# A three-layer cross network: the second operand of each group taken in two column parts, and the next group's first chunk moved

**Profiler page.** The page is one execution under the profiler, slowest core; times in us unless marked ns, Lnnn a source line. Parts: engine busy times, 40 slices in busy tenths (PEclk is TensorE's granted clock), DMA queues, the critical chain, the costliest instruction groups (busy, mean ns, idle before and its releaser), DMA issues.

```text
span 660.1 us, 11975 instructions
## 1 busy us (share of the span) xinstructions
PE 625.4 (95%) x2825; PEld 494.2 (75%) x2825; DVE 531.9 (81%) x1198; ACT 500.6 (76%) x1601; POOL 491.0 (74%) x462
## 2 busy tenths in 40 slices
PE   0499799999999999999999999999999999999998
PEld 0167577777879777787879787887879787887767
DVE  1568868988884898989994898989994898989950
ACT  2257768988874798988884798988884798988951
POOL 6758898988888888988888888988888868350000
PEclk9999989999999999999999999999999999999999
DMA  6656440403113040403123040403123040000000
GB/s 213 151 154 215 127 129 4 130 4 79 56 32 104 10 125 3 131 3 97 37 46 89 9 126 3 129 5 89 45 43 91 7 125 2 0 1 0 1 0 1
DMA packets 57087, 43.20 MB, mean 65 GB/s; under 512 B 37269, under 2 KB 40202, under 8 KB 56901
## 3 DMA queue, kind: packets, MB, share of 16 engines
q1 hardware_dynamic: 51467, 40.54, 21.0%
q0 software_dynamic: 5120, 1.29, 2.6%
q10 hardware_dynamic: 442, 0.80, 0.4%
HBM read 40.67 MB, written 1.94 MB: 65 GB/s over the span
## 4 chain that ended last, share of the span: by engine, by line
PE 80%; POOL 12%; issue 4%; DMA 1%; ACTq 1%; DVE 0%; ACT 0%; SPq 0%; POOLq 0%
PE bank L540 19%; PE bank L542 18%; PE bank L541 18%; POOL emb L385 6%; PE g_ps L563 5%; PE g_ps L553 4%; POOL pairs L257 3%; PE x_ps L495 3%; PE x_ps L501 3%; PE x_ps L502 3%; PE x_ps L503 3%; POOL pair_low L424 2%; POOL pair_high L422 1%; PE turn_ps L480 1%; DMA emb<-in_tables,ids_all 1%
## 5 line engine op out<-in xcount | busy, mean ns | idle before, releaser
L698 ACT ACTIVATE terms<-bank,x_tokens 128x128 f32<-128x128 f32 x1472 | 459.6, 510 | 104.4 <-PE bank L542 94.6
L540 PE MATMUL bank<-w_high,x_high 128*128 128x512 f32 (+1 forms) x640 | 274.8, 429 | 1.1 <-DVE x_low L833 1.0
L870 DVE SCALAR_TENSOR_TENSOR chain<-bank,x_tokens,chain 128x128 f32<-128x128 f32 x768 | 218.8, 343 | 37.9 <-PE bank L542 36.5
L542 PE MATMUL bank<-w_high,x_low 128*128 128x512 f32 (+1 forms) x640 | 249.2, 389 | 0.0
L541 PE MATMUL bank<-w_low,x_high 128*128 128x512 f32 (+1 forms) x640 | 248.9, 389 | 0.0
L849 DVE TENSOR_REDUCE x<-terms 128x64 f32<-128x1600 f32 x128 | 231.5, 1809 | 0.4
L540 PEld LDWEIGHTS bank<-w_high,x_high 128*128 128x128 f32 x640 | 120.6, 188 | 35.4 <-issue 5.9
L541 PEld LDWEIGHTS bank<-w_low,x_high 128*128 128x128 f32 x640 | 120.8, 189 | 30.4 <-issue 4.1
L542 PEld LDWEIGHTS bank<-w_high,x_low 128*128 128x128 f32 x640 | 120.2, 188 | 26.0
L385 POOL DMA_INDIRECT emb<-in_tables,ids_block x120 | 115.3, 961 | 31.0 <-issue 27.8
L257 POOL TENSOR_TENSOR pairs<-pairs,firsts 117x512 f32<-117x512 f32 x90 | 116.9, 1300 | 6.3 <-DMA pairs<-x_scratch 5.4
(11 more groups left out here) (61 smaller groups left out, 340.1 us busy)
## 6 DMA issues: line engine op xcount, KB each, us to landing
pairs<-x_scratch SPq DMA_DIRECT2D x93, 234.0 KB
firsts<-x_scratch SPq DMA_DIRECT2D x16, 234.0 KB
w<-in_w SPq DMA_DIRECT2D x4, 624.0 KB, 8.6
fields_twice<-x_scratch SPq DMA_DIRECT2D x32, 78.0 KB
w<-in_w SPq DMA_DIRECT2D x1, 2496.0 KB, 11.3
pairs<-x_scratch SPq DMA_DIRECT2D x31, 78.0 KB
emb<-in_tables,ids_block POOLq DMA_INDIRECT x120, 2.4
x_scratch<-emb SPq DMA_DIRECT2D x16, 72.0 KB, 2.3
```

Of the source, the lines that this page charges most:

```text
L540: nc.tensor.matmul(ps, high, w1_high[:, ws], start=True, stop=False)
L542: nc.tensor.matmul(ps, low, w1_high[:, ws], start=False, stop=True).then_inc(s_y, 1)
L698: ins = nc.scalar.activation(terms[t % 2][:, :, ACT_FIELDS.index(i)], bank[k % RING][:, S * r:S * (r + 1)], ACT.Copy, scale=x0_tokens[t // ...
L870: ins = nc.vector.scalar_tensor_tensor(sums, block_ps, x0_i, b1_row[:, :] if step == 0 else v, ALU.mult, ALU.add)
```

**Timings so far.**

- median of 3 runs: 662.0 us (661.7 to 663.52)
- profiled execution, its own time: 661.89 us
- its span in the trace: 660.1 us
- PE busy: 625.4 us (95%)
- DVE busy: 531.9 us (81%)
- ACT busy: 500.6 us (76%)
- POOL busy: 491.0 us (74%)
- mean granted TensorE clock: 0.995
- chain that ended last: PE 80%, POOL 12%, issue 4%, the rest 1% or less each

**Task.**

```python
def _cin_forward(x, weights, biases):          # x: 512 rows, 39 fields, 16 coordinates
    x0 = xk = x
    for idx, s in enumerate([128, 128, 128]):
        fk = [39, 128, 128][idx]
        w = weights[idx].reshape(39, fk, s)
        out = einsum('bid,bjd,ijs->bsd', x0, xk, w) + biases[idx][None, :, None]
        outs.append(out)
        xk = out
    return sum(concatenate(outs[1:], axis=1), axis=-1)

e = stack([tbl_f[ids[:, f]] for f in range(39)], axis=1)     # embeddings
z = _cin_forward(e, ...)
h = relu(concatenate([z, dense_ctx], axis=1) @ W_top1 + b_top1)
y = relu(h @ W_top2 + b_top2) @ W_top3
```

**Patch.** x1 of every group is written in two parts: columns 0 to 127 (the first tile's) where the whole was written before, in tile 3 of the group ahead, and columns 128 to 511 in the group's own tile 0, on ACT after its first bank (bank 1) and on DVE after its second bank (bank 2) and the piece of the sum that follows it. Before, only group 0 was split so. TensorE's first tile waits for the first part, its second tile for the rest. The next group's first chunk, which overwrites x1_ps, moves from behind bank 4 of tile 0 to behind bank 8.

```diff
-LAYER0_AT = ((0, 4), (1, 3), (1, 8), (2, 3), (2, 6), (3, 1), (3, 3))
+LAYER0_AT = ((0, 8), (1, 3), (1, 8), (2, 3), (2, 6), (3, 1), (3, 3))
 X1_HIGH_AT = (3, 2)
 X1_LOW_AT = (3, 2)
+X1_HIGH_REST_AT = (0, 0)
+X1_LOW_REST_AT = (0, 1)
...
-                if isinstance(n, int) and u == 0:
-                    pe.wait_ge(s_fhigh, 1)
-                    pe.wait_ge(s_flow, 1)
-                elif t % GROUP_TILES == 0 or isinstance(n, int) and u == 1:
-                    q = n * GROUPS + t // GROUP_TILES
+                q = n * GROUPS + t // GROUP_TILES
+                if t % GROUP_TILES == 0:
+                    pe.wait_ge(s_fhigh, q + 1)
+                    pe.wait_ge(s_flow, q + 1)
+                elif t % GROUP_TILES == 1:
                     pe.wait_ge(s_x1h, q + 1)
                     pe.wait_ge(s_x1l, q + 1)
...
             def take_x1_high(n, g):
                 act.wait_ge(s_chunk, (n * GROUPS + (g + 1)) * CHUNKS)
-                x1_columns(g, slice(0, GROUP)).then_inc(s_x1h, 1)
+                x1_columns(g, slice(0, TILE)).then_inc(s_fhigh, 1)
+
+            def take_x1_high_rest(n, g):
+                act.wait_ge(s_flow, n * GROUPS + (g + 1))
+                x1_columns(g, slice(TILE, GROUP)).then_inc(s_x1h, 1)
...
+                    if (tile, q) == X1_HIGH_REST_AT and t > 0:
+                        take_x1_high_rest(*group_of(n, g))
...
             def take_x1_low(n, g):
+                dve.wait_ge(s_fhigh, n * GROUPS + (g + 1))
+                x1_columns(g, slice(0, TILE)).then_inc(s_flow, 1)
+
+            def take_x1_low_rest(n, g):
                 dve.wait_ge(s_x1h, n * GROUPS + (g + 1))
-                x1_columns(g, slice(0, GROUP)).then_inc(s_x1l, 1)
+                x1_columns(g, slice(TILE, GROUP)).then_inc(s_x1l, 1)
...
                     if (tile, at) == X1_LOW_AT and ahead:
                         take_x1_low(*group_of(n, g + 1))
+                    if (tile, at) == X1_LOW_REST_AT and t > 0:
+                        take_x1_low_rest(*group_of(n, g))
```

More of the change, by code:

```diff
@@ L746, in _ @@
             take_tokens(0, 0)
[L748 to L751, removed]
+            take_x1_high(0, 0)
+            take_x1_high_rest(0, 0)
             def take_z1(n):
@@ L896, in _ @@
                 .then_inc(s_spread, 1)
[L897 to L900, removed]
+            take_x1_low(0, 0)
+            take_x1_low_rest(0, 0)
             def tile_work(n, t, ahead):
```

**Estimate beforehand.** PE was taken to set the end from about 193 us, POOL working without a pause before. Ten first chunks losing some 12 to 13 us, less 2 us at the start, made about 11 us more: 673 us, range 668 to 677.

**Effect.** Run time went up by 1.9%.

The changed kernel takes 675.36 us (673.98 to 675.57), the kernel before 662.0 us: a ratio of 1.019, with a 95% interval of 1.0177 to 1.0203: slower, clear of noise; whether by 2% the interval leaves open. The profiled execution took 674.05 us, with a span of 672.2 us, 12.1 us more than before.

What follows compares the result with a forecast made beforehand.

Steps and rivals of the forecast that it cites:

- The bound: Whole kernel: from about 193 us PE runs without a gap and sets the end; before, POOL works without a pause.
- the new wait: Next group's first chunk, tile 0, waits for DVE's rest of x1_low: 1.2 to 1.3 us in groups 6 to 15.
- The sum: Whole kernel: some 12 to 13 us lost in ten groups against 2 us gained early, about 11 us more.
- The signal and the restart: At the first chunk in tile 0, after x1_ps is free: raises PE's loss from 1.0 to about 1.2 to 1.3 us.
- The start: Chunks of groups 2 and 5, waiting 4.3 and 1.2 us for POOL: four banks go ahead, gain counted as 2 us.
- The other side: Tile 0: DVE reaches the rest of x1_low before PE ends bank 8, giving 659 us; chance of faster 0.06.
- the 2.8 us of the start: Before 192.5 us: four banks' matmuls ahead of chunks that wait for POOL, at most 2.8 us gained.

**Why the prediction was right, and which steps were off.**

**Main cause.** In tile 0 of thirteen of the sixteen groups, PE stops until VectorE has written the rest of x1_low, since the next group's first chunk of layer 0 overwrites the PSUM tile that it is read from. VectorE reaches that instruction only behind its second piece of the previous tile's sum: in the changed kernel it ends at 311.93 us, and the chunk, due at 311.24, starts at 312.14. With only this one instruction put ahead of that piece, the kernel takes 663.56 us instead of 675.36, against 662.0 us before. That is the shown cause of 11.8 of the 13.4 us.

**The bound and the new wait: right.** The prediction said that PE sets the end from about 193 us on, that its first tile wasn't waiting for x1_low, so that an earlier first part could bring nothing there, and that the chunk would now wait for VectorE. Forecast per group were 1.2 to 1.3 us in ten groups, 12 to 13 us; measured are 12.55 us in ten groups. VectorE's rest of x1_low was sized at 0.62 us and took 0.60 to 0.61.

**How the 1.25 us is made up: partly missed.** The prediction had PE arrive at the chunk unhindered and stop once. PE stops twice: moving the chunk away brings banks 5 to 8 forward by 1.14 us, and bank 7 then waits for the PSUM bank that VectorE is still emptying. In the kernel before with only the chunk moved, and x1 written whole as before, this stop remains, and costs 0.30 us per group; that kernel takes 662.97 us. The sum still came out, because the chunk's start is set by VectorE's end, whichever way PE loses the time before it. The signal and the restart, put at 0.2 to 0.3 us, are 0.2 us from VectorE's end to the weight load (311.93 to 312.13) and 0.11 us more between the first two matmuls (0.34 instead of 0.23 us). The Trainium skill, "Perfetto Trace Analysis", in the section "Per-instruction lifecycle: what the profiler-reported window actually captures", says that the propagation of a semaphore falls outside the reported window of an instruction; this trace agrees, with those 0.2 us in no instruction's record and the wait labelled "issue" in six of the ten groups.

**The start: too hopeful, and helped by luck.** The prediction counted 2 us of gain where PE waits for POOL early on, and ten chunks with the new wait. Measured is a gain of 0.99 us up to group 5. Between the x1_low of groups 1 and 2, the stretch in which group 2's chunk waits for POOL, the change gained 2.7 us (41.58 to 38.92 us). In the two other kernels with the later chunk this stretch gained only about 1 us: it takes 40.67 us with the chunk moved alone, and 40.53 us with the rest of x1_low put ahead. PE's timeline at the chunk of tile 3, first in the changed kernel, then in the one with the rest put ahead, shows the difference:

```profile
106.79 0.50 PE L503 MATMUL x_ps<-pair_high,w_high 117*128 117x512 f32 x1 [0.28 <-POOL pair_low L426]
107.13 0.40 PE L504 MATMUL x_ps<-pair_high,w_low 117*128 117x512 f32 x1
```

```profile
106.88 0.80 PE L503 MATMUL x_ps<-pair_high,w_high 117*128 117x512 f32 x1 [1.90 <-POOL pair_low L426]
107.47 0.63 PE L504 MATMUL x_ps<-pair_high,w_low 117*128 117x512 f32 x1
```

POOL sets this chunk's start in both. In the second kernel PE has waited 1.90 us for it, the clock is then granted at 0.50 and 0.67 (107 to 111 us), and from here to the x1_low it takes 7.86 instead of 6.30 us. In the changed kernel the clock was low some 20 us earlier (0.59 and 0.56 at 85 to 89 us), ahead of a chunk that had to wait for POOL anyhow, so it cost next to nothing. No step of the prediction foresaw these 1.6 us. The next group lost 1.45 us (34.96 to 36.41): its chunk hadn't been waiting for POOL, so it was an eleventh one with the full new wait. Where POOL had been late, in the next two groups, the new wait took the old one's place (+0.28 and -0.26 us).

**The tail: not counted.** From group 15's x1_low to the end there are 0.5 us more, and 0.6 us in the kernel with the rest put ahead, none in that with the chunk moved alone; so it goes with the split. Group 15 has no next group, so no chunk holds PE up in its tile 0, while VectorE has one instruction more to do there. PE runs into it in tile 1, where bank 7 waits for the bank that VectorE empties, first before, then in the changed kernel:

```profile
612.68 0.39 PE L542 MATMUL bank<-w_high,x_low 128*128 128x512 f32 x1
613.07 0.50 PE L540 MATMUL bank<-w_high,x_high 128*128 128x512 f32 x1
```

```profile
624.33 0.39 PE L544 MATMUL bank<-w_high,x_low 128*128 128x512 f32 x1
625.26 0.50 PE L542 MATMUL bank<-w_high,x_high 128*128 128x512 f32 x1 [0.55 <-DVE chain L880]
```

Bank 7 is due 0.23 us after the row ahead of it: it starts 0.16 us late before and 0.70 us late now.

**The sum.** In the profiled executions the parts are -0.99, +12.55 and +0.5 us, 12.1 us in all, where the prediction had -2 and +12 to 13 us, about 11 in all. The ten groups carry the forecast; the start was 1 us too hopeful even with the lucky 1.6 us in it.

**The other side.** The prediction's way to a faster kernel was that VectorE gets there in time and the 2.8 us of the start remain. With the rest put ahead VectorE does get there in time, and the start gains 2.1 us from group 1 to group 5 (157.98 to 155.90 us); the wait at bank 7 (2.7 us in ten groups) and the tail (0.6 us) take more than that. So even this kernel is a little slower than before, 1.0027 (1.0016 to 1.0037).

**What stays open.** The medians differ by 13.4 us, the two profiled executions by 12.2 us; the changed kernel's five times lie at 674.0 and at 675.4 to 675.6 us, and no trace of the longer ones is there to tell why. Their mean granted clock doesn't tell: it is 0.997 in the run of 674.05 us and in all three longer ones.

**What to carry to other kernels.**

Splitting an instruction so that its first part is ready sooner also makes its last part later, and whoever reuses its source waits for the last part: look up in the trace when the consuming engine reaches that place in its own order, here behind a 1.81 us piece of a sum that could wait, as the kernel with the rest of x1_low put ahead of it shows. When work is moved away from a place in a saturated engine's order, what follows there comes sooner by its length, so look at what buffers that next work reuses. When a profile names a releaser, compare its end with the start that it is said to release, over two or three repeats; a label that changes while the wait stays the same is no proof of a cause.

**What the runs showed of the hardware that was not expected.**

With the chunk put back to its old place and the split kept (one run, 743.86 us), PE waited 4.0 us in a group, and the clock came back at 0.50 for the 4 us that follow; over ten groups this made a wait some 2.4 us dearer on the mean. The Trainium skill, "TensorE: Matmul & The Clock Gate", in the section "HAM oscillation — how this bites in real kernels", describes a kernel in which a wait for data in every round lets the clock gate throttle again, so that the next round starts at the low clock; that run agrees, with 1.00 before the wait and 0.50 after it in this group, and 0.50 to 0.74 in the 4 us or so from the first chunk on in each of the thirteen groups with this wait.

The length of a short wait alone does not tell what the clock does. In the changed kernel, the stops of about 1 us in each later group leave the clock at 1.00, but after group 2's wait of 1.25 us it was granted at 0.59 and 0.56 in two stretches; with the rest of x1_low put ahead, after a wait of 1.26 us at the same place, it stayed at 1.00, and fell only some 20 us later, to 0.50, behind the wait of 1.90 us. The same stretches in both, the changed kernel first (PE, PEld, DVE, ACT, POOL busy, then the clock):

```profile
83.00:85.00 2.00, 1.69 (x9) 1.20 (x10) 1.85 (x7) 0.00 (x0) 1.83 (x3) 1.00 0.27 37
85.00:87.00 2.00, 2.00 (x7) 1.43 (x6) 0.00 (x0) 1.39 (x5) 1.92 (x3) 0.59 0.38 107
87.00:89.00 2.00, 2.00 (x7) 1.57 (x6) 0.95 (x4) 0.17 (x1) 1.75 (x3) 0.56 0.56 172
```

```profile
85.00:87.00 2.00, 2.00 (x10) 1.58 (x9) 0.06 (x1) 1.38 (x5) 1.92 (x3) 1.00 0.00 0
87.00:89.00 2.00, 2.00 (x11) 1.60 (x10) 2.00 (x5) 1.59 (x6) 1.75 (x3) 1.00 0.60 167
```

What decides between the two was not tried.
